# Two graph-attention layers with one adjacency: the transposed adjacency loaded and converted on another schedule, x loaded per row tile

**Profiler page.** The page is one execution under the profiler, slowest core; times in us unless marked ns, Lnnn a source line. Parts: engine busy times, 40 slices in busy tenths (PEclk is TensorE's granted clock), DMA queues, the critical chain, the costliest instruction groups (busy, mean ns, idle before and its releaser), DMA issues.

```text
span 389.0 us, 14039 instructions; the slowest of 8 cores (385.4 to 389.0 us)
## 1 busy us (share of the span) xinstructions
PE 365.8 (94%) x6103; PEld 301.8 (78%) x6103; DVE 321.0 (83%) x641; ACT 309.6 (80%) x440; POOL 40.8 (10%) x59
## 2 busy tenths in 40 slices
PE   7899878999999999999999989799999899999991
PEld 7676564777678667776786678698999899999991
DVE  1679839787886897888878987899999999699784
ACT  2666674688578666887897897899999999979994
POOL 0300100010111010101110111111001101100021
PEclk9999999999999999999999999999999999999996
DMA  7979998599697795697996645135302501400015
GB/s 206 302 143 281 207 250 211 168 242 187 163 272 192 142 264 165 177 282 169 259 203 118 176 83 111 53 99 85 72 17 58 114 3 17 46 5 3 5 49 173
DMA packets 49016, 56.16 MB, mean 144 GB/s; under 512 B 35949, under 2 KB 38202, under 8 KB 48570
## 3 DMA queue, kind: packets, MB, share of 16 engines
q1 hardware_dynamic: 48378, 53.66, 55.7%
q0 software_dynamic: 576, 1.60, 3.5%
HBM read 43.12 MB, written 2.14 MB: 116 GB/s over the span
## 4 chain that ended last, share of the span: by engine, by line
PE 71%; DVE 6%; issue 5%; ACT 4%; DMA 2%; POOL 1%; SPq 1%; POOLq 0%; DVEq 0%
PE acc L1227 28%; PE e_ps L399 16%; PE out_ps L453 6%; PE out_ps L445 6%; PE out_ps L446 6%; PE pT_ps L431 3%; PE x_ps L474 2%; DMA adj_in<-adj 2%; PE y_ps L382 2%; PE x_ps L464 1%; ACT x_all L1360 1%; PE acc L1231 1%; SPq L258 1%; ACT probs L603 1%; DVE probs L805 1%
## 5 line engine op out<-in xcount | busy, mean ns | idle before, releaser
L1227 PE MATMUL acc<-v,masks 128*128 128x65 f16 x4096 | 129.2, 193 | 3.7 <-issue 2.4
L1227 PEld LDWEIGHTS acc<-v,masks 128*128 128x128 fp8e4 x4096 | 128.3, 97 | 4.7 <-issue 2.8
L1326 ACT ACTIVATE masks<-probs,d_huge 128x2048 fp8e4<-128x2048 f32 (+1 forms) x60 | 102.3, 1791 | 0.0
L445 PE MATMUL out_ps<-h_hi,pT_hi 128*128 128x257 f16 x256 | 59.8, 274 | 0.9 <-ACT gat L619 0.9
L446 PE MATMUL out_ps<-h_lo,pT_hi 128*128 128x256 f16 x256 | 59.5, 273 | 0.0
L399 PE MATMUL e_ps<-xT_hi,y_hi 128*128 128x512 f16 x128 | 48.5, 379 | 1.0 <-DVE bankmax L780 0.9
L399 PE MATMUL e_ps<-xT_hi,y_lo 128*128 128x512 f16 x128 | 48.5, 379 | 0.0
L399 PE MATMUL e_ps<-xT_lo,y_hi 128*128 128x512 f16 x128 | 48.5, 379 | 0.0
L611 ACT ACTIVATE pT_hi<-pT_ps 128x512 f16<-128x512 f16 x64 | 38.0, 593 | 7.3 <-PE pT_ps L431 7.2
L780 DVE CUSTOM_DVE_ANT_0 probs<-e_ps,edge_bias 128x512 f32<-128x512 f32 x64 | 43.4, 681 | 0.1
L1453 DVE SCALAR_TENSOR_TENSOR masks<-masks,adjT 128x1024 int32<-128x1024 int32 (+1 forms) x40 | 40.2, 1006 | 1.8 <-ACT masks L1326 1.7
(11 more groups left out here) (156 smaller groups left out, 542.8 us busy)
## 6 DMA issues: line engine op xcount, KB each, us to landing
adj_in<-adj SPq DMA_DIRECT2D x32, 512.0 KB, 5.2
adjT_in<-adj_turned SPq DMA_DIRECT2D x32, 512.0 KB, 6.2
probs<-s_rows SPq DMA_DIRECT2D x24, 128.0 KB, 2.9
probs<-xT SPq DMA_DIRECT2D x4, 512.0 KB, 8.6
x_all<-x SPq DMA_DIRECT2D x4, 512.0 KB, 11.5
out<-x_all SPq DMA_DIRECT2D x16, 128.0 KB, 1.9
v<-values POOLq DMA_DIRECT2D x12, 130.0 KB, 3.9
q<-w SPq DMA_DIRECT2D x1, 512.0 KB, 4.8
```

What stands on the lines that cost most here:

```text
L445: nc.tensor.matmul(out_ps[:, 0:C + 1], w_hi, h3_hi[:, j, :], start=(j == 0), stop=False)
L1227: ins = nc.tensor.matmul(into, weights, v[:, h % 2, l, j, m], start=(first and unit == m == l == 0), stop=True, skip_group_check=True)
L1326: nc.scalar.activation(mask_bytes[:, slot(NT * h + j), 0, cols, j % 2], s_row, ACT.Relu, bias=d_huge[:, h, j:j + 1], scale=HUGE, saturate= ...
```

**Timings so far.**

- time, median of 3 runs: 391.87 us (391.8 to 393.31)
- the profiled execution: own time, span of its slowest core: 390.79 us, 389.0 us
- TensorE matmul busy: 365.8 us (94%)
- VectorE busy: 321.0 us (83%)
- ScalarE busy: 309.6 us (80%)
- chain that ended last, by engine: PE 71%, DVE 6%, issue 5%, ACT 4%, DMA 2%
- adjacency half, 512 KB, issue to landing: 5.2 us (median)
- transposed adjacency half, 512 KB: 6.2 us
- x, 512 KB in each of four transfers: 11.5 us
- ScalarE idle ahead of the relu (`gat`), 16 times: 39.7 us

**Reference program.**

```python
def layer0(inp, adj, W1, W2, W3):
    e = leaky_relu((inp @ W1) @ (inp @ W2).T, 0.2)
    e = where(adj > 0, e, -1e12)
    return relu(softmax(e, -1) @ (inp @ W3))

def layer1(h, adj, W, a):
    q = (h @ W).reshape(B, N, 4, 64)
    e = e_src(q)[:, :, None] + e_dst(q)[:, None]
    e = where(e >= 0, e, 0.2 * e)
    e = where(adj > 0, e, -9e15)
    return elu(softmax(e, axis=2) @ q)

x = layernorm(x + layer0(x, adj, W1, W2, W3))
x = layernorm(x + layer1(x, adj, W, a))
```

**Change tried.** The order of the transfers and of the conversions changes; their number and bytes do not. `TURNED_IN` gives, for each row tile, how many halves are converted at three places of it; none in row tiles 0 and 1, one in 2, two in most, three in 4, 6, 8, 9 and 12. The first two halves are fetched at the end of row tile 1 and no longer ahead of everything. The bit masks (`EDGES_AT`) follow later. x comes in 16 transfers of 128 KB: four ahead of row tile 0, then one each row tile.

```diff
@@ -48,6 +48,10 @@
 
 NEAR_STEPS = {10: (0, 1), 11: (2, 3), 12: (4, 5), 13: (6, 7), 14: (8,), 15: (9, 10, 11), 16: (12, 13)}
 NEAR_CUTS = {12: (0,), 13: (1,), 14: (2,)}
+TURNED_IN = {2: (0, 0, 1), 14: (1, 0, 0)}
+TURNED_IN.update({t: (1, 1, 1) for t in (4, 6, 8, 9, 12)})
+TURNED_IN.update({t: (1, 0, 1) for t in (3, 5, 7, 10, 11, 13)})
+EDGES_AT = {5: 0, 7: 1, 9: 2, 11: 3, 12: 4, 13: 5, 14: 6}
 D_READY = {10: (0, 9), 12: (9, 11), 14: (11, 13), 16: (13, 15)}
 
 
@@ -144,7 +148,7 @@
         w3_loaded = sem("w3_loaded")
         w_loaded = sem("w_loaded")
         xT_loaded = [sem(f"xT_loaded{b}") for b in range(NB)]
-        x_loaded = [sem(f"x_loaded{quarter}") for quarter in range(4)]
+        x_loaded = [sem(f"x_loaded{k}") for k in range(4)]
         adj_full = [sem(f"adj_full{half}") for half in range(2)]
         xT_first_hi = sem("xT_first_hi")
         xT_first_lo = sem("xT_first_lo")
@@ -221,6 +225,11 @@
         edges_loaded = sem("edges_loaded")
         ones_made = sem("ones_made")
 
+        def turned_in(t, place):
+
+            at = sum(sum(TURNED_IN[u]) for u in range(2, t)) + sum(TURNED_IN[t][0:place]) if t > 1 else 0
+            return range(at, at + TURNED_IN[t][place]) if t > 1 else range(0)
+
         def makes_y(t):
 
             return (t + YT) // YT if t % YT == 0 and t + YT < NT else None
@@ -273,38 +282,43 @@
                 sp.dma_start(into, s_first[first:last, :].rearrange("r n -> (r n)").partition_broadcast(P)
                              ).then_inc(s_part_loaded[part], 16)
 
-            def load_x(quarter):
-                tiles = slice(quarter * NT // 4, (quarter + 1) * NT // 4)
-                sp.dma_start(x_all[:, tiles], x[:, tiles]).then_inc(x_loaded[quarter], 16)
-
-            load_turned_edges(0)
-            load_turned_edges(1)
+            def load_x(t):
+                sp.dma_start(x_all[:, t], x[:, t]).then_inc(x_loaded[t % 4], 16)
+
             for half in range(2):
                 load_edges(1, half)
             sp.dma_start(w_in, W).then_inc(w_loaded, 16)
             sp.dma_start(a_rows.rearrange("p s d -> p (s d)"), a.partition_broadcast(P)).then_inc(w_loaded, 16)
-            for quarter in range(4):
-                load_x(quarter)
             for half in range(2):
                 turn_low(0, half)
                 load_edges(2, half)
+            for t in range(4):
+                load_x(t)
             for t in range(NT - 1):
                 if t == S_PART_AT[0]:
                     store_s(0)
-                load_turned_edges(2 * t + 2)
+                for n in turned_in(t, 0):
+                    load_turned_edges(n + 2)
                 if t == S_PART_AT[0]:
                     spread_s(0)
                 if 0 < t < NT - 3:
                     for half in range(2):
                         load_edges(t + 3, half)
+                for n in turned_in(t, 1):
+                    load_turned_edges(n + 2)
                 turn_low(t + 1, 0)
                 if t == 0:
                     load_edges(3, 0)
-                if t < NT - 2:
-                    load_turned_edges(2 * t + 3)
+                for n in turned_in(t, 2):
+                    load_turned_edges(n + 2)
                 turn_low(t + 1, 1)
                 if t == 0:
                     load_edges(3, 1)
+                if 0 < t < NT - 3:
+                    load_x(t + 3)
+                if t == 1:
+                    load_turned_edges(0)
+                    load_turned_edges(1)
             load_turned_edges(2 * NT - 1)
             store_s(1)
             spread_s(1)
@@ -679,9 +693,12 @@
                 if t == S_PART_AT[0]:
                     copy_s_part(0)
                 high_pT(t, 0)
-                linked(2 * t)
+                for n in turned_in(t, 0):
+                    linked(n)
                 high_pT(t, 1)
                 leaky(t + 1, 0)
+                for n in turned_in(t, 1):
+                    linked(n)
                 if t == S_PART_AT[1]:
                     copy_s_part(1)
                 if t in NEAR_STEPS:
@@ -698,8 +715,8 @@
                     high_y(makes_y(t))
                 if t > 0:
                     copy_q(t - 1)
-                if t < NT - 2:
-                    linked(2 * t + 1)
+                for n in turned_in(t, 2):
+                    linked(n)
                 if t == 0:
                     extended_w()
                 if t in NEAR_STEPS:
@@ -820,8 +837,7 @@
             def residual(t):
                 s = t % 2
                 dve.wait_ge(gat_full, t + 1)
-                if t % (NT // 4) == 0:
-                    dve.wait_ge(x_loaded[t // (NT // 4)], 16)
+                dve.wait_ge(x_loaded[t % 4], 16 * (t // 4 + 1))
                 nc.vector.tensor_tensor(gat[:], gat[:], x_all[:, t, :], ALU.add).then_inc(summed_full, 1)
 
             def moments(t):
@@ -930,8 +946,8 @@
                     st.ready_d(dve, *D_READY[t])
                 if t > 0:
                     mask(t + 1, 0)
-                    if t % 2 == 0:
-                        turned_edges(t // 2 - 1)
+                    if t in EDGES_AT:
+                        turned_edges(EDGES_AT[t])
                     residual(t - 1)
                     moments(t - 1)
                 mask(t + 1, 1)
```

**After the run.** The edit cost 2.0% of the run time.

| | before | after |
|---|---|---|
| median | 392.35 us (4 runs, 391.8 to 393.31) | 400.2 us (4 runs, 398.77 to 402.73) |
| ratio | | 1.0204, 95% interval 1.0147 to 1.0262 |
| profiled execution, span of its slowest core | 389.0 us | 397.0 us |
| mean span of the 8 cores | 387.1 us | 394.9 us |
| granted TensorE clock | 0.988 to 0.995 | 0.990 to 0.996 |

The changed kernel is slower by about 8 us.

A forecast was written before the change was run, and what follows sets the result against it. It took TensorE as the bound, full from 72 us to the first layer's end, so its work plus earlier holes set the time. Sum: 391.87 - 4.7 (holes recovered) + 0.5 (added stalls) = 387.7 us, range 385.3 to 391.0.

The forecast's parts named there:

- What bounds the kernel, and the late half: TensorE full from 72 us; 5.41 us of holes at 40 to 72 us from row tile 3's second adjacency half, issued 48.98.
- What clears the queue ahead of that half: Three turned halves (0.5 MB each) and 1.5 MB of x leave the queue ahead of row tile 3's second adjacency half.
- Size of the early gain: TensorE's holes from 40 to 72 us: 4.7 of 5.41 us recovered; VectorE's 5.57 us wait shrinks by about 4 us.
- The 0.7 us on top: VectorE's wait shrinks somewhat more than about 4 us if transposes ahead issue faster too; 4.7 us taken as recovered.
- What the change adds: Row tiles 4, 6, 8, 9, 12: third ScalarE conversion of 1.07 us each, 5.3 us moved; 0.5 us charged for stalls.
- The way to a slower kernel that it named: Moved transfers delay adjacency or transposes, third conversion delays turned probabilities in five tiles: over 9 us back, near 396 us; slower 0.08.

**Why the prediction was wrong.**

**Outcome.** It forecast 387.7 us, faster; the change made the kernel slower, 392.35 to 400.2 us. The main cause: the transposed adjacency comes in halves of 512 KB through two buffers, so a half can be issued only when the one two before it has been converted. Where ScalarE converts three halves in one row tile (the stretch from one relu to the next) instead of two, the half of the middle place, and the first half of the row tile behind, are issued too late: on core 0 those that ScalarE waited for had 4.6 to 7.8 us from their issue until it was ready for them, where before (core 6, row tiles 3 to 14) each had 8.7 to 13.5 us. Such a half took 3.7 to 10.5 us to land over the eight cores, with medians of 5.1 to 5.7 us. ScalarE works in order, so it stood idle for 5.5 to 13.2 us a core, 8.4 us in the mean: 3.8 us at middle places and 4.7 us at the start of the next row tile, 3.6 us of these in row tile 10 (before: 0.0 us on five cores, 1.0 to 1.7 us on three). The exponentials and turned probabilities behind it came late for TensorE. With a buffer of their own for four of the five added halves, issued a row tile earlier, the same bytes and the same work took 393.07 us.

**What bounds the kernel, and the late half: right.** The prediction held that TensorE is full from 72 us to the end of the first layer and that its holes before come from one late half of the adjacency. On core 6 before, TensorE was idle for 0.04 us in all from 72 to 224 us; only the last window, to 240 us, has holes, 1.35 us of them. VectorE's wait of 5.57 us for that half fell to 0.99 us on core 6 and 0.40 us on core 0, and row tiles 1 to 3 got 3.9 us shorter.

**What clears the queue ahead of that half: half wrong.** It named three halves of the turned adjacency and 1.5 MB of x; by the program's order there were four such halves, two issued at 5.7 us and two at 38.4 and 44.95 us. With x changed alone the kernel took 392.79 us, ratio 1.0004, with the wait still at 5.66 us; with the turned adjacency changed alone row tiles 1 and 2 took 26.66 us, as with both (30.33 us before). The x transfers, issued 21 to 27 us before that half, had no share in the delay that shows.

**Size of the early gain: near.** 4.7 us were forecast, 3.9 us came (42.30 to 38.38 us for row tiles 1 to 3). The forecast let that half land in 5.2 us from an unchanged issue at 48.98 us; on core 6 it was issued at 47.66 us and took 6.6 us, so it was in 4.0 us earlier. The 0.7 us on top had no row behind them.

**What the change adds: the step that failed.** The prediction priced a third conversion by ScalarE's time, 1.07 us each, found room for it in the 2.6 us of idle time ahead of each relu, and charged 0.5 us for all. Row tiles 4 to 12 lost 10.75 us. As a price of ScalarE's work alone 0.5 us was near: with the added (third) halves converted but not loaded, the five cost 1.0 us beside a kernel without them, and 0.0 us in row tile 4. (For row tile 12 it quoted ScalarE busy for 14.07 of 16 us; that window, 208 to 224 us, is mostly row tile 13, and row tile 12 had 11.66 of 14.54 us. The sum does not hang on it.) What was left out is when the data come: the ring cost 6.4 us, and loading the added halves even with the buffer of their own 1.8 us more. It took the transfer for granted because the bytes stay the same, and did not ask how long after its issue each half is needed. The idle time ahead of the relu does not help there: it lies at the end of the row tile, and the waits in the middle or at the start. By the rows of before the question could be put: the half of a middle place waits for the last conversion of the row tile before it. Before, row tile 10's last conversion on core 6 started at 176.66 us and the next relu at 181.40; the middle place comes 3.5 us behind a relu (3.47 us in the kernel whose third halves need no load). So a half for that place has 181.4 + 3.5 - 177.7 = 7.2 us at best, less what stands ahead of it in the queue, against a median landing of 6.2 us and a longest one of 13.7 us on that core before. On core 0 after, the five middle places had 4.6 to 5.4 us.

The Trainium skill ("Trainium Kernel Development and Optimization", Best Practices) advises to double-buffer so that DMA and compute overlap. This case's trace agrees for two evenly spaced halves per row tile (no wait on core 6 before) and shows where it ends: at three, unevenly spaced, two buffers no longer cover a transfer of 3.7 to 10.5 us.

**The way to a slower kernel that it named: the right side, partly the right cause.** It put 396 us on a late adjacency or transposes plus the third conversion. Adjacency and transposes were hardly late: for transposes TensorE waited 0.3 us on core 0. The late transfers were the turned halves themselves, and they were late by their issue more than by crowding: with the same bytes, the added halves issued a row tile earlier, 7 of the 8 us were gone. Slower had been given a chance of 0.08; the added bytes were looked at as load and not as a deadline.

**The account**, in mean spans of the profiled executions (387.1 to 394.9 us, +7.8):

| part | us | by (sums over row tiles 4 to 12, where not said otherwise) |
|---|---|---|
| row tiles 1 to 3 | -3.9 | measured, turned schedule alone gives it too |
| of the five third halves (the added ones, converted at the middle place) four in the ring instead of a buffer of their own, issued a row tile earlier | +6.4 | 130.27 - 123.85 |
| what loading the third halves still costs with that buffer, row tile 12's in the ring among it | +1.8 | 123.85 - 122.06 |
| ScalarE's five conversions | +1.0 | 122.06 - 121.08 |
| row tiles 4 to 12 with no third half at all | +1.6 | 121.08 - 119.52 |
| row tiles 13 to 15 | +0.3 | 31.26 - 30.94 |
| start and second layer | +0.6 | differences between executions, since these stretches vary by as much or more over the other kernels |

The sums are those of row tiles 4 to 12: 119.52 us before, 130.27 after, 123.85 with the buffer of their own, 122.06 with the third halves converted but not loaded, 121.08 with them left out.

The 1.6 us have one likely part: VectorE's bit masks moved from the even row tiles to 5, 7, 9, 11 and 13, where they stand ahead of the layer norm in VectorE's order. Taken out of there, row tiles 5, 7 and 11 got 0.3 to 0.45 us shorter each, but 13 did not, others grew, and the kernel's time did not change beyond its interval (ratio 1.0031 beside 1.0025). That the layer norm is what they delay is argued, not shown, and the rest of the 1.6 us stays open. Open too is how much of the 6.4 us comes from the buffers and how much from the place in the queue: the first half of row tile 10, the most waited for, stood behind 1 MB of adjacency that it had been issued ahead of before.

**What to carry to other kernels.**

For each transfer into a ring of buffers, work out the time from its issue (when the buffer comes free, and what stands ahead of it in the queue) to its use, and hold it against the slowest landing in the trace, not the median: a schedule with the same bytes and the same engine time can lose what it wins by that alone. Look at the halves behind the added one as well, since over half of the waiting came in the next stage. Idle time of an in-order engine at the end of a stage pays for extra work there, but not for a wait with critical work behind it. Where one change moves two things, price each: here x had no measurable part in either the gain or the loss.

**What the runs showed of the hardware.**

- The landing time of a 512 KB half of the turned adjacency in the changed kernel ranged from 3.7 to 10.5 us over eight cores (medians 5.1 to 5.7 us), and the waits for turned halves from 5.5 to 13.2 us over eight cores that run the same program.
- With four of the added halves moved to their own buffer, the ring's halves took longer to land on core 0 (median 6.9 us, in the changed kernel 5.4 us), and yet ScalarE waited less for all of them together (1.8 + 0.9 = 2.7 us instead of 9.1). The median landing time alone did not tell who waits.
- Five 128x1024 fp8 pieces set by GpSimd from 19.70 to 24.22 us held a VectorE operation without any wait in between: its bias (`edge_bias` from `adj_in`, 0.68 us otherwise) started at 19.69 us and took 5.07 us, and the first relu came 3.1 us later (48.97 beside 45.83 us in the mean of the cores). The Trainium skill ("SBUF — State Buffer") states that GpSimd and VectorE share an SBUF port pair that, for certain VectorE operations, one of them holds for a whole instruction while the other blocks. The two rows agree with that, though here VectorE sat through several of GpSimd's instructions, and no run here shows that this operation is one of those.
